# Rope sum of the cross-attention on VectorE instead of POOL, with context tiles loaded three steps ahead

**Profiler page.** One profiled execution on the slowest core, in us unless ns is written; L12 is line 12 of the kernel. 1 busy time (PEld: TensorE's weight loads), 2 busy tenths in 40 slices (PEclk: granted clock), 3 DMA queues, 4 the chain that ended last, 5 costly groups with the idle time before them and its releaser, 6 DMA issues. The chain is left out here.

```text
span 2537.6 us, 37651 instructions
## 1 busy us (share of the span) xinstructions
PE 2307.2 (91%) x13236; PEld 1409.0 (56%) x13236; DVE 1546.3 (61%) x1761; ACT 1150.5 (45%) x1195; POOL 1721.4 (68%) x776
## 2 busy tenths in 40 slices
PE   6579999999999999999999999999497999797999
PEld 5434444444444444444444444444296777597888
DVE  4266666666666667666666666666185777577222
ACT  4224444444444445444444444444243555444454
POOL 7227777777887788888888788878443888634111
PEclk9979999999999999999999999999798999998999
DMA  4311211112111111111211211121353344352000
GB/s 130 104 54 45 70 53 61 59 52 66 63 50 46 64 58 61 46 57 59 67 46 54 62 67 46 54 63 38 121 202 128 129 151 155 127 213 75 17 25 25
DMA packets 119699, 194.33 MB, mean 77 GB/s; under 512 B 36497, under 2 KB 87441, under 8 KB 115537
## 3 DMA queue, kind: packets, MB, share of 16 engines
q1 hardware_dynamic: 119632, 193.46, 22.8%
HBM read 95.37 MB, written 46.66 MB: 56 GB/s over the span
## 5 line engine op out<-in xcount | busy, mean ns | idle before, releaser
L1037 POOL TENSOR_TENSOR sums<-sums,probs 128x1024 f32<-128x1024 f32 x384 | 996.9, 2596 | 282.8 <-ACT probs L854 263.8
L940 DVE TENSOR_REDUCE maxima<-tops 128x2 f32<-128x1024 f32 x512 | 625.5, 1222 | 298.0 <-PE tops L792 297.9
L854 ACT ACTIVATE probs<-scores 128x2048 f32<-128x2048 f32 x256 | 480.8, 1878 | 422.6 <-PE scores L812 369.1
L824 PE MATMUL o_ps<-probs,v_tokens 128*64 128x512 f32 x2048 | 494.2, 604 | 0.0
L792 PE MATMUL tops<-k_hi,q_hi 64*128 64x512 f32 x1024 | 259.7, 504 | 67.4 <-DVE maxima L940 65.4
L824 PEld LDWEIGHTS o_ps<-probs,v_tokens 128*64 128x64 f32 x2048 | 130.2, 136 | 226.0 <-issue 207.4
L792 PEld LDWEIGHTS tops<-k_hi,q_hi 64*128 64x128 f32 x1024 | 96.9, 186 | 238.5 <-issue 125.1
L1032 POOL TENSOR_TENSOR sums<-probs 128x1024 f32<-128x1024 f32 x64 | 180.8, 2825 | 42.6 <-ACT probs L854 42.6
L807 PE MATMUL scores<-q_hi,k_lo 64*128 64x512 f32 x1024 | 204.9, 396 | 0.0
L807 PE MATMUL scores<-q_hi,k_hi 64*128 64x512 f32 x1024 | 204.2, 395 | 0.6 <-ACT probs L854 0.2
L807 PE MATMUL scores<-q_lo,k_hi 64*128 64x512 f32 x1024 | 204.3, 395 | 0.0
(11 more groups left out here) (176 smaller groups left out, 4542.9 us busy)
## 6 DMA issues: line engine op xcount, KB each, us to landing
q_rotated<-q_rows SPq DMA_DIRECT2D x64, 256.0 KB, 2.3
k_rotated<-k_rows SPq DMA_DIRECT2D x64, 256.0 KB, 4.0
divisor<-inv_d SPq DMA_DIRECT2D x64, 256.0 KB, 3.8
o_self<-o_raw SPq DMA_DIRECT2D x32, 512.0 KB, 4.2
po_o_raw<-o_self SPq DMA_DIRECT2D x16, 1024.0 KB, 4.8
ca_q_swapped<-ca_q_rows SPq DMA_DIRECT2D x64, 256.0 KB, 2.4
o_cross<-ca_o_sb SPq DMA_DIRECT2D x32, 512.0 KB, 3.1
pc_o_raw<-o_cross SPq DMA_DIRECT2D x16, 1024.0 KB, 4.8
```

Source lines behind the costliest of these rows:

```text
L824: mm = nc.tensor.matmul(o_ps[head[h]], v[u][:, 2 * kp + j, head[h]], probs[s % 2][:, j, h], start=(s % 4 == 0 and j == 0), stop=(s % 4 == ...
L854: nc.scalar.activation(probs[s % 2][:], scores[:], ACT.Exp, scale=SCALE).then_inc(s_exp.sem, 1)
L940: nc.vector.tensor_reduce(maxima[:, qt // 4, j, :, qt % 4:qt % 4 + 1], tops[:], AX.X, ALU.max) \
L1037: nc.gpsimd.tensor_tensor(sums[hf][:], sums[hf][:], probs[s % 2][:, j], ALU.add) \
```

**Old kernel.**

| what | before |
|---|---|
| median of three runs | 2545.75 us (2539.41 to 2545.94) |
| profiled execution: time, span | 2539.36 us, 2537.6 us |
| TensorE busy, whole span | 2307.2 us (91%) |
| VectorE busy, whole span | 1546.3 us (61%) |
| ScalarE busy, whole span | 1150.5 us (45%) |
| POOL busy, whole span | 1721.4 us (68%) |
| first and last score product of the cross-attention start | 1963.5 us, 2196.7 us |
| cosine half on VectorE (mean, 58 in 1970 to 2190 us) | 679 ns |
| rope sum on POOL (mean, 30) | 2371 ns |
| issue of one key or value transfer on SyncE's queue | about 0.6 us |

**Computes.**

```python
def _rope(x, sin, cos):
    xe, xo = x[..., ::2], x[..., 1::2]
    re = xe * cos - xo * sin
    ro = xe * sin + xo * cos
    return jnp.stack((re, ro), axis=-1).reshape(x.shape)

def _attn(xq, ctx, wq, wkv, wo, bo):
    q = _heads(xq @ wq)
    k, v = jnp.split(ctx @ wkv, 2, axis=-1)
    q = _rope(q, sq, cq)
    k = _rope(_heads(k), sk, ck)
    sim = jnp.einsum('bhnd,bhmd->bhnm', q, k) * DH ** (-0.5)
    a = jax.nn.softmax(sim, axis=-1)
    o = jnp.einsum('bhnm,bhmd->bhnd', a, _heads(v))
    return o.transpose(0, 2, 1, 3).reshape(...) @ wo + bo
```

**Modification.** The rope sum of a pair is done by VectorE, in the step before its score instead of two before, after the cosine of the first half of pair t + 3 and ahead of the sums of the exponentials. POOL keeps the sine multiplication and the division. The key and value tiles become eight of each; three pairs are loaded before the first step, and step t issues the load for pair t + 3.

```diff
@@ -36,6 +36,7 @@
 GT = HALF // P
 EPS = 1e-5
 CHUNK = HALF // 2
+RING = 2 * B
 SCALE = DH ** -0.5
 STEPS = 2 * KT // 2
 
@@ -1250,8 +1251,8 @@
         z = several("q_rows", 2, [P, N], F32)
         z_swap = several("q_swapped", 2, [P, N], F32)
         q = several("q_rope", 4, [P, N], F32)
-        k = several("keys", B, [P, P], F32)
-        v = several("values", B, [P, P], F32)
+        k = several("keys", RING, [P, P], F32)
+        v = several("values", RING, [P, P], F32)
         probs = several("probs", 2, [P, KT, 2, M], F32)
         row_max = several("row_max", 2, [P, KT, 2], F32)
         sums = several("sums", 2, [P, KT, 2], F32)
@@ -1268,7 +1269,7 @@
         s_whi, s_wlo = (Counter(sem(f"ca_{n}"), 1) for n in ("whi", "wlo"))
         s_proj, s_evac, s_cos = (Counter(sem(f"ca_{n}"), 2) for n in ("proj", "evac", "cos"))
         s_swap = [Counter(sem(f"ca_swap{u}"), 2, 16) for u in range(2)]
-        s_kv = [Counter(sem(f"ca_kv{b}"), 4, 16) for b in range(B)]
+        s_kv = [Counter(sem(f"ca_kv{b}"), 4, 16) for b in range(RING)]
         s_sin, s_rope, s_score, s_max, s_shift, s_exp, s_total, s_recip, s_norm, s_turn, s_p, s_pv, s_o = (
             Counter(sem(f"ca_{n}"), 1) for n in ("sin", "rope", "score", "max", "shift", "exp", "total", "recip", "norm",
                                                  "turn", "p", "pv", "o"))
@@ -1299,8 +1300,8 @@
                     sp.dma_start(w_raw[:], io["w_cross"][hp]).then_inc(s_w.sem, 16)
 
                 def load(t):
-                    b = t % B
-                    wait(s_pv, t - B, 1)
+                    b = t % RING
+                    wait(s_pv, t - RING, 1)
                     for h in range(2):
                         sp.dma_start(k[b][rows[h], rows[h]], k_dram[t, rows[h]]).then_inc(s_kv[b].sem, 16)
                         sp.dma_start(v[b][rows[h], rows[h]], v_dram[t, rows[h]]).then_inc(s_kv[b].sem, 16)
@@ -1309,8 +1310,9 @@
                 for dst, src in ((cos[:], io["cos"]), (sin[:], io["sin"])):
                     sp.dma_start(dst, src).then_inc(s_in, 16)
                 weights(1)
-                sp.wait_ge(s_zero, 2 * B)
-                load(0)
+                sp.wait_ge(s_zero, 2 * RING)
+                for t in range(3):
+                    load(t)
                 next_weights.load(sp)
                 for t in steps:
                     if real(t + 2):
@@ -1322,8 +1324,8 @@
                         wait(s_o, t - 3, 1)
                         sp.dma_start(pair_rows(o_dram, (t - 3) % B, (t - 3) // B),
                                      o_sb[(t - 3) % 2][:].rearrange("p (c n) -> p c n", n=CHUNK)).then_inc(s_store[(t - 3) % 2].sem, 16)
-                    if real(t + 1) and t + 1:
-                        load(t + 1)
+                    if t >= 0 and real(t + 3):
+                        load(t + 3)
                     if (t + 1) % B == 0 and real(t + 1 + 2 * B):
                         weights((t + 1) // B + 2)
                 for u in range(2):
@@ -1344,10 +1346,6 @@
                         u = t % 2
                         after(pool, s_swap[u], (t + 2) // 2, 2)
                         nc.gpsimd.tensor_tensor(z_swap[u][:], z_swap[u][:], sin[:], ALU.mult).then_inc(s_sin.sem, 1)
-                        after(pool, s_sin, t + 2, 1)
-                        after(pool, s_cos, t + 2, 2)
-                        row = q[(t + 2) % 4]
-                        nc.gpsimd.tensor_tensor(row[:], row[:], z_swap[u][:], ALU.add).then_inc(s_rope.sem, 1)
 
             @block.tensor
             def _(pe):
@@ -1366,12 +1364,12 @@
                     mm.then_inc(s_proj.sem, 1)
 
                 def score(t):
-                    after(pe, s_kv[t % B], t // B, 4)
+                    after(pe, s_kv[t % RING], t // RING, 4)
                     after(pe, s_rope, t, 1)
                     done(pe, s_shift, t - 1, 1)
                     for qt in range(KT):
                         mm = nc.tensor.matmul(scores[:, qt].rearrange("p h m -> p (h m)"), q[t % 4][:, qt * P:(qt + 1) * P],
-                                              k[t % B][:], start=True, stop=True)
+                                              k[t % RING][:], start=True, stop=True)
                     mm.then_inc(s_score.sem, 1)
 
                 def turn(t):
@@ -1386,7 +1384,7 @@
                     after(pe, s_p, t, 1)
                     done(pe, s_o, t - 1, 1)
                     for i in range(2):
-                        mm = nc.tensor.matmul(o_ps[:, halves[i]], v[t % B][:], p[t % 2][:, halves[i]], start=True, stop=True)
+                        mm = nc.tensor.matmul(o_ps[:, halves[i]], v[t % RING][:], p[t % 2][:, halves[i]], start=True, stop=True)
                     mm.then_inc(s_pv.sem, 1)
 
                 for t in steps:
@@ -1467,6 +1465,11 @@
                           .then_inc(s_shift.sem, 1)
                     if real(t + 3):
                         cosine(t + 3, 0)
+                    if real(t + 1):
+                        after(dve, s_cos, t + 1, 2)
+                        after(dve, s_sin, t + 1, 1)
+                        row = q[(t + 1) % 4]
+                        nc.vector.tensor_tensor(row[:], row[:], z_swap[1 - u][:], ALU.add).then_inc(s_rope.sem, 1)
                     if real(t):
                         after(dve, s_exp, t, 1)
                         done(dve, s_norm, t - 2, 1)
```

**Outcome.** Change in run time: +0.61%.

The kernel after takes 2557.42 us in the median of five runs (2555.36 to 2561.12) beside 2541.58 us of the kernel before in five runs (2538.53 to 2545.94). The ratio is 1.0061, with a 95% interval from 1.0044 to 1.0077, so it is slower by 0.6%, some 15.8 us. The profiled executions have spans of 2553.6 and 2537.6 us. The table cuts their difference of 16.0 us at four marks that both traces have: the first memset of the cross-attention, the first and the last group of score products, and the first operation of the next phase.

What follows compares the result with a forecast made beforehand. The prediction took TensorE as the bound where the change acts. Its terms, -10 us for loads, +6 for regular steps, +7 for weight-remainder steps and +2 for the start, summed to +5 us, 2550 us, range 2540 to 2562.

Steps and rivals of the forecast that it cites:

- a change within 0.3%: Whole kernel: time within 0.3% of before, chance 0.52; faster by over 0.3% got 0.15, slower by over 0.3% got 0.33.
- Loads three steps ahead: Cross-attention score products: three steps of lead remove TensorE's idle time charged to the context tile loads, about -10 us.
- The sum waits for POOL's sine: VectorE's chain between two scores: the rope sum waits for POOL's sine multiplication, moving the next score from 2083.52 to near 2084.0.
- seven such steps: Steps with a weight remainder: VectorE's chain ends near 2084.7, +1.0 us each after recovery, +7 us in all.
- half of a delay comes back: Regular steps: a delayed score lets the next swap land relatively earlier, leaving +0.25 us in each of 24, +6 us.
- The start costs +2 us: Start of the cross-attention: eight more transfers of some 0.6 us issue go ahead of the first swap, +2 us.
- the two terms for the steps: Between scores: +6 us for 24 regular steps and +7 us for seven steps with a weight remainder.
- That nothing is recovered: Steps, slower rival: 0.5 us in each regular step, 1.4 us in each of seven, +15 us, 2561 us; no own chance.
- The rival without a wait for POOL: Steps: if the sum does not wait for POOL, only the seven steps pay, about 2543 us; no own chance.

**Why the prediction held in its range, and where its terms failed.**

The forecast was 2550 us with a range from 2540 to 2562 us; measured were 2557.42 us. In the change itself +5 us were forecast and +15.8 us measured, a slowdown of 0.61%, where a change within 0.3% had been called likelier. That the time lies in the range is in part luck: the forecast started from a median of the kernel before, 2545.75 us, that was 4.2 us above the later one of 2541.58 us.

The cross-attention has 32 score products, one in each step, so 31 intervals from start to start; 25 of them lie between the fourth score and the 29th. The main cause of the slowdown is the rope sum on VectorE, which stands between two scores and waits there for POOL. With the loads in place and only the sum on POOL again, the kernel took 2536.37 us, with the sum on VectorE 2557.42 us; from the first score to the last the two took 219.63 and 239.98 us. With POOL's sine multiplication cut to 8 columns of 1024 those 239.98 us fell to 225.60 us, so about 14.4 of the 20.4 us hang on that multiplication, mostly through the sum and in part through the weight remainder (the subtraction that makes the low part of the query weights in every fourth step; its mean fell from 1799 to 1143 ns). Of the other 6.0 us, 3.8 lie in the six middle steps with a weight remainder, which still waits there for POOL's division, and 2.2 in the first and last three intervals; no run separates these. The second cause is the late first score, +7.3 us in the traces, of which 6.3 us also come with the loads alone. Taken in the other order, the sum alone, without the early loads, took 2549.43 us, 8.4 us above the kernel before, and the early loads on top made it 8.0 us slower: they then bring their late start, while the sum hides their gain.

The steps of the prediction, one by one:

- Loads three steps ahead take about 10 us of TensorE's idle time away. This held for the loads alone: the 25 intervals from the fourth score to the 29th fell from 189.96 to 179.91 us, and the last three by 1.65 us. With the sum on VectorE the gain did not show: 239.41 us from first to last score without the early loads, 239.98 us with them. Both waits end at the same score, and the longer one counts; in the sum of terms the gain and the sum's cost still add up rightly, if the cost is counted against steps without waits, as it was.
- The sum waits for POOL's sine, at +0.25 us in a regular step and +1.0 us in a step with a weight remainder. The mechanism is shown by the sum's durations, 1.21 us alone and 2.24 us behind a running sine, and by the run with the sine multiplication cut to 8 columns, where every sum takes 1.21 to 1.24 us. The sizes held in the middle: against the loads alone, the six intervals with a remainder came out 0.99 us longer each (49.38 against 43.46 us) and the 19 others 0.31 us (142.28 against 136.45 us), 11.75 us in all where the two rates make 10.75 us. The count of seven such steps was one too many, as two of the eight remainders lie ahead of the first score. That half of a delay comes back held only in part: behind a late score the interval is often 7.2 us and the sum takes 1.22 to 1.41 us, so the wait is not paid in every step, but no middle interval is below 7.22 us, against 7.15 to 7.17 us for most with the loads alone, so nothing is won back.
- The start costs +2 us. This term was too small. The first score came 28.12 us after the phase's first memset instead of 20.84 us, +7.3 us. The prediction put 2 us on eight issues of about 0.6 us, less than their sum, and did not look at what else stands in the queue. They delayed the 1 MB weight ahead of the first swap by 5.3 us, the sine that needs the swap started only 8.2 us after that weight was issued (7.1 us before), and the first sum then waited for the second sine (3.27 us). With the loads alone the delay was 6.3 us, so the sum's own part is 1.0 us; with the loads of two of the three pairs put behind the swaps the first score came after 19.91 us and the kernel took 2548.06 us.
- The first and last three intervals had no term of their own. This is the larger miss: the two terms for the steps, +6 and +7 us, leave 2.25 us for these six intervals, and with the loads in place the sum made the first three longer by 26.15 - 20.94 = 5.2 us and the last three by 22.17 - 18.78 = 3.4 us. With the sine multiplication cut to 8 columns only 1.9 and 0.3 us of that were left, so most of it is again waiting for POOL. In these places the pipeline is not full, a sum takes up to 3.10 us behind a sine, and TensorE's granted clock is about half of full speed behind idle times of 2.9 and 2.8 us (0.56 from 1990.5 to 1994 us, where a score takes 3.45 us, and 0.54 from 2205.8 to 2209.5 us, where one takes 3.65 us).
- That nothing is recovered, the rival for a slower end, was put at +15 us (its own terms, -10 + 12 + 9.8 + 2, make +13.8 us, and its 1.4 us for a step with a remainder is 1.2 us by the times it names). It met the total nearly, but by luck: the middle steps stayed near the smaller rates, and the loss that the terms lacked lay at the start and the ends. The rival without a wait for POOL is refuted by the run with the cut multiplication; its terms make -1 us, not the -3 us of its 2543 us.

Added up, the measured terms are -11.8 us for the loads within the steps, +20.4 us for the sum and +7.3 us for the start, +15.9 us; forecast were -10, +13 and +2 us. The table of stretches also bounds what is not explained: +2.5 us ahead of the phase and -2.4 us behind its last score lie in work that the change does not touch or that follows it, and no run tells them from the differences between executions.

**What to carry to other kernels.**

Before an operation with two operands in SBUF, the on-chip memory, moves from POOL to VectorE, look in the trace at when POOL is busy at the place where it will stand: it costs its own duration and what is left of POOL's instruction, and if the next product waits for it, both are on the path. A transfer issued early on an in-order queue delays what stands behind it; prefetches belong behind the transfer that the first products wait for, not ahead of it. Price the fill and the drain of a pipeline as terms of their own, and try the two parts of a change each alone, since here one part was worth 11.8 us within the steps without the other and nothing with it.

**What the runs showed that was not expected.**

- A chain of many small loads can starve the DMA engines: with twelve transfers of 16 KB issued one after the other, about 0.64 us each, they were busy for 0.16 of 8 us, at 40 GB/s, while a transfer of 1 MB waited its turn and then, with the swaps behind it, ran at 306 GB/s.
- The wait between VectorE and POOL works both ways: late in the phase a sine multiplication that starts at 2196.93 us, inside a rope sum from 2196.62 to 2197.84 us, takes 3.15 us instead of 2.38 us.
- The weight remainder's mean moved from 1799 ns with the change to 983 ns with the loads of two pairs issued later, although neither it nor POOL's work was touched. Which of the two starts first decides who waits: 0.02 us behind the division the remainder took 2.17 us, and 0.07 us ahead of it, in the kernel with the later loads, it took 0.43 us and the division 2.11 us instead of 1.91 us.
